# Left attention numbers as columns of the table rows, and another order of the first weights, the last routing steps and the first expert's loads

### What is the reference?

```python
xn = _layernorm(x)
# graph step: only the first 6250 edges reach the output
xt = (xn @ weight).reshape(-1, 4, 64)
alpha_l = einsum('ehd,hd->eh', xt[src], attn_l)
alpha_r = einsum('ehd,hd->eh', xt[dst], attn_r)
alpha = softmax(leaky_relu(alpha_l + alpha_r, 0.01), axis=1)
tmp = einsum('nh,nhd->nd', alpha[:n], xt[dst[:n]])
gnn = broadcast_to(tmp[:, None, :], (n, 4, 64)).reshape(n, 256)
# mix: q, k, v of xn; sums over all nodes of k k v, k v and v, then
y = 0.5 * (q q . kkv) + s2 * (q . kv) + s4 * vsum
x = x + gnn + (y[1:] / y[0]) @ Wproj.T + bproj
# experts: top-1 routing by a gate, 977 places in each expert
h = _layernorm(x)
x = x + gate * (relu(h @ w1[e] + b1[e]) @ w2[e] + b2[e])
```

### Which lines change?

The left numbers become the first four columns of the table row (264 numbers for 260), so that the second table, its staging tile and its 25 stores are gone; the gather of left numbers reads the table as rows of four numbers, with the node's index times 66. The projection of k loses the four columns, the projection of `xt` gains them. The fill of the slots reads four empty rows of each partition where it read two rows twice. In the first tile the key weights and the bias are split ahead of the other weights. The last routing steps stand in another order, with a buffer of its own for the last pair. The second expert's first weights wait for the first expert's rows, and 12 matmuls stand in the place of 18 ahead of the experts.

```diff
-TW = D + GH
+TW = D + 2 * GH
-W_XT, W_R, W_K, W_L = 2 * D, 3 * D, 3 * D + GH, 4 * D + GH
+W_L, W_XT, W_R, W_K = 2 * D, 2 * D + GH, 3 * D + GH, 3 * D + 2 * GH
...
-        BI_A, AGAIN = 2, 2
+        BI_A = 4
         BLANK = E * SLOTS // FILLS_A
-        blank = sb("blank", [BLANK // (AGAIN * BI_A), BI_A, RW])
+        blank = sb("blank", [BLANK // BI_A, BI_A, RW])
... (sync_a)
-                if u == 0 and inside(t - 2, TILES):
-                    sp.wait_ge(s_alr, t)
-                    sp.dma_start(alr_v[:, bass.ds(t - 2, 2), :], alr[:, bass.ds(t - 2, 2), :]).then_inc(s_zero, 16)
                 if u == 1 and inside(t - 1, 2 * FILLS_A):
                     sp.dma_start(slots[bass.ds(t * (BLANK // 2) - BLANK // 2, BLANK), :]
-                                 .rearrange("(p r i) d -> p r i d", r=AGAIN, i=BI_A),
-                                 blank[:].unsqueeze(1).to_broadcast([BLANK // (AGAIN * BI_A), AGAIN, BI_A, RW])
-                                 ).then_inc(s_zero, 16)
+                                 .rearrange("(p i) d -> p i d", i=BI_A), blank[:]).then_inc(s_zero, 16)
... (scalar_a, each tile)
-                    act.activation(alr[:, t, :], p_k[u][0:PT, D:D + GH], ACT.Copy).then_inc(s_alr, 1)
... (scalar_a, ahead of the first tile)
+            step(-1, 1, lambda d, n: (d - 1) // n, ("xn",))
             act.wait_ge(s_wk, 16)
             act.activation(w_hi[:, :, W_K:W_K + D], w_raw[:, :, W_K:W_K + D], ACT.Copy).then_inc(s_whi, 1)
-            step(-1, 1, lambda d, n: (d - 1) // n)
+            act.wait_ge(s_bias, 48)
+            act.activation(b_two[:], b_raw, ACT.Copy).then_inc(s_whi, 1)
+            step(-1, 1, lambda d, n: (d - 1) // n, ("rest",))
... (tensor_a)
-                    project(p_k[u][0:PT, 0:D + GH], u, W_K, D + GH, s_kmm, (2 * D, D, first))
+                    project(p_k[u][0:PT, 0:D], u, W_K, D, s_kmm, (2 * D, D, first))
...
-                    project(p_t[u][0:PT, XT0:XT0 + TW], u, W_XT, TW, s_xtmm)
+                    project(p_t[u][0:PT, XT0:XT0 + TW], u, W_L, TW, s_xtmm)
... (gpsimd_b)
+        entries = table.rearrange("n (e g) -> (n e) g", g=GH)
...
                         pool.indirect_dma_start(
-                            alr_g[:, p, u, :], None, alr_table,
+                            alr_g[:, p, u, :], None, entries,
                             bass.IndirectOffsetOnAxis(ap=idx[:, p, 0, u:u + 1], axis=0)).then_inc(s_g[p], 16)
... (tensor_b, end)
+            pe.wait_ge(s_sqd, PAIR_N * FILLS)
+            places(PAIR_N - 3, p_sel[0])
             turn_rows(PAIR_N - 2, p_tr)
-            pe.wait_ge(s_sqd, PAIR_N * FILLS)
             turn_rows(PAIR_N - 1, p_sel[1])
-            gate_rows(PAIR_N - 2, p_tr)
-            places(PAIR_N - 3, p_sel[0])
-            gate_rows(PAIR_N - 1, p_y[0])
+            gate_rows(PAIR_N - 2, p_tr, x_T)
+            gate_rows(PAIR_N - 1, p_y[0], q_fT[:, 1, :, :])
... (vector_b, end)
             part(PAIR_N, "rows")
-            part(PAIR_N + 1, "rows")
             part(PAIR_N, "share")
             part(PAIR_N + 1, "place", GEV_P22)
+            part(PAIR_N + 1, "rows")
             part(PAIR_N + 1, "route", GEV_G23)
+            part(PAIR_N + 2, "route", GEV_G24)
             part(PAIR_N + 1, "share")
-            part(PAIR_N + 2, "route", GEV_G24)
... (build_experts)
-        WARM_UP = 18
+        WARM_UP = 12
... (sync_e)
+                    if isinstance(e, int) and e == 0:
+                        sp.wait_ge(s_rows[0], 16)
+                        sp.wait_ge(s_rows[1], 16)
                     if ahead:
                         wait(sp, s_wlo, PIECES * (e + 1))
                         sp.dma_start(w1_raw[:], w1[bass.ds(e + 1, 1), :, :].rearrange("o (k p) f -> p (o k) f", p=128)
```

More of the change, by code:

```diff
@@ L134, in build @@
 def build(nc, x, src, dst, wg, attn_l, attn_r, wqkvT, bqkv, wprojT, bproj, temp, gate_w, gate_b, w1, b1, w2, b2,
-          consts, pair_sel, out, table, alr_table, slots):
+          consts, pair_sel, out, table, slots):
     x_v = x.rearrange("(t p) d -> p t d", p=PT)
@@ L138, in build @@
     table_v = table.rearrange("(t p) d -> p t d", p=PT)
-    alr_v = alr_table.rearrange("(t p) d -> p t d", p=PT)
     with ExitStack() as whole:
@@ L167, in build @@
             temp_p = keep("temp_p", [128, 3, G])
-            xx = keep("xx", [128, G, 2, ND])
             sel = keep("sel", [128, 12, 128], F32R)
@@ L180, in build @@
             marks = (ones_b, tri_b, one_hot, before, eps2, half2)
-            sync_a, gpsimd_a, scalar_a, tensor_a, vector_a, sel_raw, acc_sb, x5, p_acc, p_sum = build_a(
-                nc, sem, ExitStack(), x_v, src, dst, wg, attn_l, attn_r, wqkvT, bqkv, temp, consts, table_v, alr_v, slots,
+            sync_a, gpsimd_a, scalar_a, tensor_a, vector_a, sel_raw, acc_sb, xx, x5, p_acc, p_sum = build_a(
+                nc, sem, ExitStack(), x_v, src, dst, wg, attn_l, attn_r, wqkvT, bqkv, temp, consts, table_v, slots,
                 x_all, q_full, idx_all, cst, ident, rq, ones64, temp_p, sel, marks)
             sync_b, gpsimd_b, scalar_b, tensor_b, vector_b, bring, turn_first = build_b(
-                nc, sem, ExitStack(), table, alr_table, out_v, slots, x_all, q_full, idx_all, cst, ident, coef, coef5, lin,
+                nc, sem, ExitStack(), table, out_v, slots, x_all, q_full, idx_all, cst, ident, coef, coef5, lin,
                 gram, sums, rq, ones64, temp_p, xx, x5, sel, sel_raw, pair_sel, loads, marks, idx, alr_g, acc_sb, p_acc,
@@ L219, in _, with build_a @@
                 vector_e(dve)
-def build_a(nc, sem, scope, x_v, src, dst, wg, attn_l, attn_r, wqkvT, bqkv, temp, consts, table_v, alr_v,
+def build_a(nc, sem, scope, x_v, src, dst, wg, attn_l, attn_r, wqkvT, bqkv, temp, consts, table_v,
             slots, x_all, q_full, idx_all, cst, ident, rq, ones64, temp_p, sel, marks):
@@ L269, in build_a @@
         feat = feat_full[0:PT]
-        alr = sb("alr", [PT, TILES, GH])
         acc_sb = sq_full
-        x5 = ext_full[:].rearrange("p s h d -> p (s h d)")[:, 0:G * H * ND].rearrange("p (g h i) -> p g h i", g=G, h=H)
+        spare = ext_full[:].rearrange("p s h d -> p (s h d)")
+        x5 = spare[:, 0:G * H * ND].rearrange("p (g h i) -> p g h i", g=G, h=H)
+        xx = spare[:, G * H * ND:G * H * ND + G * HD].rearrange("p (g a i) -> p g a i", g=G, a=2)
         ones_b, tri_b, one_hot, before, eps2, half2 = marks
@@ L290, in build_a @@
         s_kmm, s_qvmm, s_xtmm = sem("s_kmm"), sem("s_qvmm"), sem("s_xtmm")
-        s_alr, s_kc, s_qc, s_v, s_xt = sem("s_alr"), sem("s_kc"), sem("s_qc"), sem("s_v"), sem("s_xt")
+        s_kc, s_qc, s_v, s_xt = sem("s_kc"), sem("s_qc"), sem("s_v"), sem("s_xt")
         s_sq, s_ss, s_ssm, s_norm, s_rn, s_rsq, s_nmr = (sem("s_sq"), sem("s_ss"), sem("s_ssm"), sem("s_norm"),
@@ L302, in build_a @@
         BRING = 44
-        XT0 = 2 * PT
+        XT0 = 512 - TW
         KK = 3
@@ L322, in attn_cols @@
         def attn_cols(a):
-            return view(a[:, 0, W_R:W_R + 1], 0, [[WC, 2], [W_L - W_R, 2], [1, GH]])
+            return view(a[:, 0, W_L:W_L + 1], 0, [[WC, 2], [W_R - W_L, 2], [1, GH]])
         def run(eng, first, last, step):
@@ L359, in step @@
                     sp.dma_start(table_v[:, t - 1, :], t_st[:, 1 - u, :]).then_inc(s_tst[1 - u], 16)
-                if u == 0 and inside(t - 2, TILES):
-                    sp.wait_ge(s_alr, t)
-                    sp.dma_start(alr_v[:, bass.ds(t - 2, 2), :], alr[:, bass.ds(t - 2, 2), :]).then_inc(s_zero, 16)
                 if u == 1 and inside(t - 1, 2 * FILLS_A):
                     sp.dma_start(slots[bass.ds(t * (BLANK // 2) - BLANK // 2, BLANK), :]
-                                 .rearrange("(p r i) d -> p r i d", r=AGAIN, i=BI_A),
-                                 blank[:].unsqueeze(1).to_broadcast([BLANK // (AGAIN * BI_A), AGAIN, BI_A, RW])
-                                 ).then_inc(s_zero, 16)
+                                 .rearrange("(p i) d -> p i d", i=BI_A), blank[:]).then_inc(s_zero, 16)
             run(sp, 0, TILES + 1, step)
-            sp.wait_ge(s_zero, 16 * (FILLS_A + TILES // 2))
+            sp.wait_ge(s_zero, 16 * FILLS_A)
             sp.wait_ge(s_tst[0], 16 * TILES // 2)
@@ L418, in scalar_a, with step @@
             act.activation(norm[:, 0, 0:1], eps_t[:], ACT.Sqrt).then_inc(s_init, 1)
-            def step(t, u, div):
+            def step(t, u, div, parts=("xn", "rest")):
                 if inside(t, TILES):
@@ L430, in step @@
                                    ACT.Copy).then_inc(s_wrap, 1)
-                if inside(t + 2, TILES):
+                if "xn" in parts and inside(t + 2, TILES):
                     act.wait_ge(s_nmr, t + 3)
@@ L446, in step @@
                     act.activation(qk_sq[:, u, 0:D], q_all[:, t, :], ACT.Square).then_inc(s_sq, 1)
-                if inside(t + 3, TILES):
+                if "rest" in parts and inside(t + 3, TILES):
                     act.wait_ge(s_mv, t + 4)
@@ L461, in step @@
```

(86 more changed lines are left out.)

### What does the profiler show before the change?

The page is one execution under the profiler, slowest core; times in us unless marked ns, Lnnn a source line. Parts: engine busy times, 40 slices in busy tenths (PEclk is TensorE's granted clock), DMA queues, the critical chain, the costliest instruction groups (busy, mean ns, idle before and its releaser), DMA issues.

```text
span 1181.1 us, 29623 instructions
## 1 busy us (share of the span) xinstructions
PE 1089.5 (92%) x9917; PEld 841.8 (71%) x9917; DVE 859.2 (73%) x2235; ACT 728.1 (62%) x1515; POOL 620.0 (52%) x612
## 2 busy tenths in 40 slices
PE   4999899889999999999999999659999999999992
PEld 3666666566665767676666766459999998999992
DVE  6988888888875677777777777634777767777753
ACT  4555555555557777766776767336666666767662
POOL 4877677767776566666666665410124223322323
PEclk9999999999999999999999999869999999999996
DMA  4222222222311111212111114141233222332200
GB/s 115 68 65 66 64 68 65 66 64 71 89 44 36 34 46 50 54 47 53 50 44 48 47 46 134 54 113 41 70 72 106 86 72 79 102 84 71 73 15 17
DMA packets 72445, 76.45 MB, mean 65 GB/s; under 512 B 30023, under 2 KB 59336, under 8 KB 72255
## 3 DMA queue, kind: packets, MB, share of 16 engines
q1 hardware_dynamic: 45050, 55.90, 16.3%
q0 software_dynamic: 26896, 19.11, 6.9%
q10 hardware_dynamic: 432, 0.57, 0.3%
HBM read 42.29 MB, written 35.80 MB: 66 GB/s over the span
## 4 chain that ended last, share of the span: by engine, by line
PE 60%; DMA 29%; ACT 3%; DVE 3%; issue 3%; POOL 1%; SPq 0%; DVEq 0%; ACTq 0%; POOLq 0%
DMA table<-t_st 24%; PE p_o L1727 12%; PE p_h L1704 12%; PE p_y L1020 8%; PE p_sel L1004 7%; PE p_dp L1121 4%; DMA q_all<-in_w 3%; PE p_tr L1080 2%; PE p_y L1039 2%; PE p_dp L1053 2%; PE p_tr L1133 1%; PE p_x L1712 1%; PE p_dp L1063 1%; PE p_tr L1106 1%; DMA x_all<-in_x 1%
## 5 line engine op out<-in xcount | busy, mean ns | idle before, releaser
L1621 POOL DMA_INDIRECT out<-res,token x64 | 98.2, 1535 | 305.1 <-DVE res L1803 290.5
L854 ACT ACTIVATE sq<-p_sel 128x1000 f32<-128x1000 f32 x200 | 202.0, 1012 | 68.4 <-PE p_sel L1004 68.1
L400 POOL TENSOR_TENSOR feat<-qk_ext 125x544 f32<-125x544 f32 x150 | 179.2, 1224 | 48.4 <-ACT qk_ext L429 48.2
L1748 DVE TENSOR_TENSOR h_lo<-h,h_hi 128x492 fp32r<-128x492 f32 x128 | 85.0, 668 | 100.0 <-ACT h_hi L1648 99.5
L1727 PE MATMUL p_o<-w_hi,h_hi 128*123 128x256 f32 x512 | 146.1, 285 | 0.9 <-DVE h_lo L1748 0.9
L1727 PE MATMUL p_o<-w_hi,h_lo 128*123 128x256 f32 x512 | 143.8, 281 | 0.0
L1727 PE MATMUL p_o<-w_lo,h_hi 128*123 128x256 f32 x512 | 143.7, 281 | 0.0
L1644 ACT ACTIVATE h<-p_h,b_now 128x492 f32<-128x492 f32 x128 | 85.1, 665 | 76.9 <-PE p_h L1704 70.1
L585 DVE TENSOR_TENSOR feat<-p_k,qk_ext 125x2176 f32<-125x2176 f32 x50 | 121.2, 2425 | 13.3 <-ACT qk_ext L429 12.6
L561 PE MATMUL p_acc<-feat,v 125*32 125x512 f32 x800 | 106.1, 604 | 2.3 <-POOL kv L407 2.3
L1020 PE MATMUL p_y<-sq,coef 128*32 128x250 f32 x1600 | 105.3, 380 | 2.8 <-ACT sq L854 2.4
(11 more groups left out here) (257 smaller groups left out, 2795.6 us busy)
## 6 DMA issues: line engine op xcount, KB each, us to landing
q_all<-in_w SPq DMA_DIRECT2D x16, 1024.0 KB, 12.9
slots<-blank SPq DMA_DIRECT2D x24, 334.4 KB
slot_rows<-slots SPq DMA_DIRECT2D x16, 501.6 KB
table<-t_st SPq DMA_DIRECT2D x50, 127.0 KB
out<-row SPq DMA_DIRECT2D x25, 250.0 KB
x_all<-in_x SPq DMA_DIRECT2D x22, 250.0 KB
out<-res,token POOLq DMA_INDIRECT x64, 5.2
q_all<-in_b SPq DMA_DIRECT2D x1, 984.0 KB
```

What stands on the lines that cost most here:

```text
L400: pool.tensor_tensor(products(u, h, h + 1), held_k(u, h, h + 1), shifted_k(u, h, h + 1), ALU.mult).then_inc(s_kkp, 1)
L854: act.activation(sq[:, g, r:r + 2, 2 * h:2 * h + 2, :].rearrange("p r c n -> p r (c n)"), bank[:].rearrange("p (r n) -> p r n", r=2)[:, :, ...
L1621: pool.indirect_dma_start(out, bass.IndirectOffsetOnAxis(ap=token[:, (2 * p + b - 2) % 4, i:i + 1], axis=0), res[:, b, i, :], None, bounds ...
L1748: dve.tensor_tensor(h_lo[:, c % 4, :], h32[:, c % 4, :], h_hi[:, c % 4, :].bitcast(F32), ALU.subtract).then_inc(s_hlo, 1)
```

### How fast was the old version?

| what | value |
|---|---|
| time, median of 3 (lowest to highest) | 1188.73 us (1187.99 to 1188.86) |
| profiled execution: its time, its span | 1182.9 us, 1181.1 us |
| granted TensorE clock, mean | 0.975 |
| busy: TensorE, its weight load | 92%, 71% |
| busy: VectorE, ScalarE, GpSimd | 73%, 62%, 52% |
| chain that ended last: TensorE, DMA | 60%, 29% |
| of it the DMA `table<-t_st` | 24% |
| moved by DMA, mean | 76.45 MB, 65 GB/s |

### What happened to the run time?

The edit saved 3.0% of the run time.

The changed kernel takes 1152.7 us (median of four runs, 1149.5 to 1153.7) where the kernel before takes 1188.4 us beside it: a ratio of 0.970, 95% interval 0.968 to 0.972, or 36 us less. The profiled execution has a span of 1150.7 us for 1181.1, 30.4 us less, and it is this difference that the traces can divide up.

The account below looks back on a forecast made before the run. The prediction took the first stage to be bound by how fast SyncE's queue drains. Gains of 38 us there, 5 for the border load and 2 for routing sum to 45: 1188.7 - 45 = 1144 us, range 1130 to 1176.

Parts of the forecast that it names:

- The main cause: First stage: the 12.36 us table store leaves the chain of waits, because about 2.5 us saved exceeds 2.0 us of waiting.
- what held the queue: SyncE's queue in the first stage: counted by transfers; dropping one of five per pair saves about 2.5 us of 12.36.
- the gain a pair: First stage: 1.5 us saved of each 13.02 us pair over 25 pairs, 38 us, with 50 us as upper limit.
- what comes next: First stage: VectorE is the next limit, its large products 5.75 us apart, 11.5 us a pair.
- the border to the experts: Passage into the experts: 5 us, half the 10.71 us first row load, with weights now waiting; perhaps 2 us from reordered routing.
- the start: First tile: the new order of the first weights was counted as nothing.
- The rivals by bytes: SyncE's queue held by bytes, not pieces: only the border gains, about 1180 us; chance one in seven.
- the slower kernel of 1197 us: Bytes hold the queue, wider rows stretch each store 0.19 us, expert's second weights come late; slower given 0.04.

### Why was the prediction right, and where it was wrong?

**The main cause, as predicted: the table store leaves the chain of the first stage.** In the kernel before, two tiles waited for one store that took 12.36 us to land, and ScalarE stood 45.3 us for these stores in 23 waits over the whole stage. After the change no such wait is left, two tiles take 11.47 us, and the 49 tiles between the first and the last large product of VectorE take 281.1 us for 312.4. These 31.3 us are more than the whole profiled gain of 30.4. With the removed store of the left numbers and the smaller pieces of the fill (a piece is one contiguous run of bytes) both put back, the kernel took 1187.3 us for 1152.7: these two edits are the gain. Alone, the store put back took 1172.8 us and the smaller pieces 1157.4.

**Wrong: what held the queue.** What the runs show: the fill of 82 partitions ran two packets at a time, as if on two of the 16 DMA engines, and that was the queue's limit; laid over 80 and 48 partitions, with nothing else changed, the kernel before took 1154.5 us, which is all that the change gained. The prediction counted transfers instead, one fifth fewer, to get 2.5 us a pair, more than the 2.0 us of waiting. The store left the chain as forecast, but for another reason, so the figure was right by luck. A store of the same bytes put back in 5 pieces left the first stage as short as without it (VectorE's last large product at 300.1 us in both). In 250 pieces of 16 bytes from 125 partitions it moved that mark to 325.3 us, and in 224 pieces from 112 partitions only to 302.9. So it matters over which partitions the pieces are laid. The packet records show the rest. From 100 to 230 us of the kernel before, the fill's packets ran two at a time, and there were at least two packets of the queue under way in all but 0.1 us, while the 16 engines together were busy for 22.7%. With 80 partitions up to 18 of the fill's packets overlapped, and the queue had none under way for 39.7 of the 130 us. If an engine takes one packet at a time, the queue was held by the two engines of the fill. The change eased them from two sides, without touching the layout that made them the limit: in the changed kernel, too, two or more packets were under way in all but 0.1 us. It is TensorE that now sets the pace: with the fill over 80 partitions and a queue that often stood empty, the 49 tiles took 282.8 us, no less than the 281.1 after the change.

The Trainium skill, page "DMA: Bandwidth & Descriptors", section "Why a DMA increments its semaphore by 16 and not by 1", states that a transfer runs on the largest number of engines up to 16 that divides the slowest dimension of both of its sides. By it, 82 partitions get 2 engines, 125 get 5, as 5 do, and 80, 48 and 112 get 16. No record here names an engine, but the packets under way at once agree with the rule: two of the fill's from 82 partitions and up to 18 from 80; of the 16-byte ones up to 6 from 125 and up to 18 from 112 (slightly more than the engines of the rule, which fits if the records of neighbouring packets overlap a little).

**Mis-sized: the gain a pair.** The prediction took 1.5 us in 25 pairs, 38 us, from one pair of 13.02 us. The mean over the stage was 312.4 / 49 x 2 = 12.75 us, because its first and last pairs are shorter, and (12.75 - 11.47) x 24.5 is the measured 31.3.

**Right in the size, not in the engine: what comes next.** The forecast floor of 11.5 us a pair, from VectorE's large products 5.75 us apart, was met at 11.47. The chain of waits after the change names TensorE alone in this stage, though; VectorE's products now start at alternate distances (5.58 and 5.91 us), and it has a gap of 0.3 us ahead of some of them.

**Mis-sized: the border to the experts.** The prediction gave it 7 us: 5 for the first load of rows, once the next expert's weights no longer run beside it, and 2 for the new order of the routing. Measured: 2.0 us in all. The load took 9.47 us for 10.71, and from the last store of `out` to the last scatter of rows passed 16.9 us for 17.6. The traces of the other kernels say the same of the load: 10.44 us with the weights beside it, and 8.81 to 9.53 us in five without. The load is slow by itself and was never half the weights' doing.

**Missed: the start.** The new order of the first weights was counted as nothing. VectorE's first large product came at 19.0 us for 21.0, and at 19.0 to 19.5 us in all six kernels with the changed start, 21.0 and 21.6 in the two without; which of the edits there does it was not taken apart.

**Missed: the second stage gave time back.** Between VectorE's last large product and the last store of `out` 4.5 us were lost again. The second stage's first matmul came 1.8 us sooner behind that product (8.7 us for 10.5), but from it to the last store the stage took 414.7 us for 408.4. Of these 6.3 us, 2.4 lie ahead of the first store of `out` (36.8 us after the first matmul, 34.4 before), where TensorE was granted the lower clock for 6.8 us. The changed code is not what brings that on: the kernel before with nothing but its fill over 80 partitions had the same 6.8 us and took 37.1 us there, and the changed kernel with a small store in 5 pieces had no such fall and took 34.2. The other 3.9 us lie in five of the 24 distances between the stores, 16.9 to 17.2 us where most are near 16.1. The two kernels with this stage's code of before have one and none of these, the six with the changed code three to five. Whether the wider rows or something else lengthens them, no run takes apart, and it stays open.

**The rivals by bytes** (about 1180 us, and the slower kernel of 1197 us) asked for a queue held by bytes. With the same bytes and the fill over 80 partitions the wait vanished and the kernel took 1154.5 us, so that condition did not hold here.

### What carries over to other kernels?

When a store lands late and the DMA engines are idle on the mean, ask how each transfer of that queue is laid over the engines before counting transfers or bytes: a fill of 82 partitions, two packets at a time, held this stage, and 80 freed it. Counting how many packets of a transfer run at once shows it. Small pieces are dear where they share the busiest engines: 250 pieces of 16 bytes cost 25 us of the stage from 125 partitions and 3 us from 112 (224 pieces). And do not halve a load because something runs beside it: look first at how long such a load takes alone.

### What did the runs show of the hardware?

Small pieces cost more than their records say. In the trace a packet of 16 bytes has a median of 9 ns and one of 1,040 bytes 47 ns, yet 250 small ones a pair lengthened the first stage by 25.2 us, about 1 us a pair. If the 250 share five engines (up to 6 of these packets were seen at once), each has 50 of them, 0.45 us a pair by their records, an estimate. What these writes to HBM hold up beyond their packet time was not separated.

A long issue went with a full queue: SyncE's table stores took 2.73 us to issue in the median before and 0.26 us after, with 16 bytes more a row and the two other edits to the queue. Lines of the tile view, before and after (duration in ns min/median/max):

```profile
L359 SPq DMA_DIRECT2D table<-t_st x50: 268/2734/4166, 24.9 to 337.7; - x50
L358 SPq DMA_DIRECT2D table<-t_st x50: 262/263/1047, 22.7 to 302.5; - x50
```

With nothing but the fill over 80 partitions it was 0.27 us. A short issue does not clear the queue, though: with the fill's smaller pieces put back the median was 0.28 us and ScalarE still waited 20.6 us for the stores.

The granted clock of TensorE fell near the passage from the first stage to the second in both kernels, for 3.4 us before (339.5 to 343.0 us by the clock record) and for 6.8 us after the change (326.3 to 333.1). Windows of the kernel after (start:end, length, busy time and instructions of TensorE, its weight load, VectorE, ScalarE and GpSimd, then granted clock, DMA share, GB/s):

```profile
310.00:320.00 10.00, 10.00 (x101) 7.66 (x99) 9.34 (x25) 7.23 (x11) 8.12 (x7) 1.00 0.15 31
320.00:330.00 10.00, 7.76 (x73) 4.37 (x70) 3.38 (x9) 7.66 (x10) 7.16 (x7) 0.81 0.10 22
330.00:340.00 10.00, 10.00 (x87) 7.58 (x86) 3.49 (x10) 6.43 (x11) 3.70 (x3) 0.85 0.10 23
340.00:350.00 10.00, 9.87 (x97) 6.11 (x97) 6.77 (x17) 6.93 (x9) 7.22 (x7) 1.00 0.22 51
```

In the chain there, 16 matmuls take 1.90 us at 327.5 and 0.98 us at 333.7, at 1.2 GHz and then at 2.4 GHz. Ahead of the fall TensorE had stood 1.56 us and waited for ScalarE; in the kernel before it had stood 2.30 us and waited for GpSimd. The second product of GpSimd in the second stage is 32.7 us ahead of its time before where the first was 35.3: 2.6 us of the gain went there.
